# Another order and other tile distances of the pieces in each engine's list of a step

## The chip, the cores and the metric

One Trainium2 chip, all 8 cores; each core runs the same program on its own part of the sequence. The time of an execution is that of the slowest core, in microseconds (us). Engines are TensorE (PE; its weight loads are shown as PEld), VectorE (DVE), ScalarE (ACT), GpSimd (POOL) and SyncE (SP, which issues DMAs). The engines run their own lists of instructions in order and wait for each other on semaphores.

## The reference, cut to what matters

The input is x, (4, 1024, 128) in float32. A single-head causal attention with a residual and a layer norm comes first, then six layers (`DEPTH = 6`) of local attention and a gated feed-forward, each with a residual, then one more residual and layer norm:

```
for i in range(DEPTH):
    x = attn_layer(shift_tokens(x), Wqkv[i], q_scale[i], k_scale[i], Wo[i]) + x
    x = ffn_layer(shift_tokens(x), ln_g[i], ln_b[i], W1[i], b1[i], W2[i], b2[i]) + x
```

`shift_tokens` replaces half of the channels by those of the token before. `attn_layer` projects to q, k and v (16 heads of 64), normalizes q and k per head by their l2 norm, rotates them, and lets every window of 32 tokens see itself and the window before. `ffn_layer` is a layer norm, a product with W1 into a value and a gate part, gelu of the gate times the value, and a product with W2.

## The kernel before

A core holds 640 tokens of one of the four sequences, as five tiles of 128 tokens. Six layers of five tiles make 30 tile numbers, 0 to 29; tile T is tile T mod 5 of layer T // 5. The feed-forward of a layer runs over chunks of tiles (0, 1), (2, 3) and (4).

The work on a tile is cut into pieces, which are Python functions such as `project_k`, `turn_q`, `scores`, `weigh` on PE, `square_k`, `exps`, `copy_v`, `fetch` on ACT, `rotate_k0`, `share`, `top`, `bias` on DVE, `add_k`, `norm_k` on POOL. Each engine has one list of such pieces, written out by hand, and a loop `for s in STEPS` that walks the list once per step s. `at_tile(s - 2, weigh)` means that step s does `weigh` for tile s - 2; `at_chunk(s - 1, centre)` does `centre` for the chunk whose step is s - 1; `at_weights` splits the next layer's weights. So the order of a list and the distances in it set the order in which each engine meets its waits. SP moves v into place (`move_v`) and loads weights; its list is not part of the change.

In this document a step is counted by the tile r whose K is projected in it, and runs from one `project_k` (L619, first of six matmuls) to the next. A chunk's feed-forward runs in the steps with r mod 5 = 4 (tiles 0 and 1 of the layer), 1 (tiles 2 and 3) and 3 (tile 4); steps with r mod 5 = 0 and 2 have none and are called plain here. What a step does, across the engines:

- PE projects q, k, v of tile r (L619 to L621), turns q, k, p and o by transposes (L598), and does `scores` of tile r - 1 (L655, L659), `weigh` and `outputs` of tile r - 2 (L671, L680); for a chunk `mean` (L688), `variance` (L694), `spread` (L701), `up` (L714 to L716) and `down` (L725).
- ACT copies what PE turned (L828, L868), squares k and q (L845, L850), takes the exponentials of tile r - 1 in two halves (`exps`, L894, eight instructions each), copies v (`copy_v`, L874), and starts the next tile's input (`fetch`, L818, L819); for a chunk `gain` (L905, L906) and `gates` (gelu, L913). Exponential and gelu each need their own table, so a chunk costs two table loads.
- DVE rotates (L1036, L1040), sums squares (`sum_k` L1068, `sum_q` L1073), floors them (`floor_k` L1077, `floor_q` L1081), scales k (`scale_k`, L1086), takes the maxima of the scores (`top`, L1092) and from them the bias of the exponentials (`bias`, L1100), totals and shares out (`total` L1111, `share` L1122), adds x (`add_x`, L1127), copies v's second half (L1106), finishes `fetch` (L1016, L1017); for a chunk `shift` (L1133, L1134), `centre` (L1140), `add_eps` (L1145), `diagonal` (L1151), `normed` (L1159), `low_part` (L1164), `hidden` (L1169), `add_y` (L1176).
- POOL takes inverse roots by a power (`norm_k` L472, `norm_q` L477, `deviation` L496), adds the two halves of a rotation (`add_k` L481, `add_q` L485), squares for the variance (`squares`, L490), and splits weights into a high and a low part (L339, called K, Q, W1 and V split).

Waits that matter below: `exps` waits for `bias`; `share` for `weigh`, and `scores` of the next tile for `share`, whose PSUM bank it takes over; the turn of q (`turn_q`, 0) for `copy_v`, 0, two places earlier in a ring of two PSUM banks; `fetch` of tiles 0, 2 and 4 of a layer for the chunk of the layer before that ended in the step just before; `project_k` for `fetch`; `add_q` on POOL for the last rotation of q (`rotate_q1`, L1040).

## Time and profile before

| | before |
|---|---|
| time of 3 runs, slowest core | 683.07 us median (682.84 to 687.04) |
| span of the profiled execution, slowest core | 680.5 us (cores from 678.2 to 680.5) |
| busy PE / DVE / ACT / POOL | 573.6 / 562.1 / 521.1 / 421.2 us |
| the same as a share of the span | 84% / 83% / 77% / 62% |

A page of the profile gives the span, how busy each engine is and which waits are long. The span runs from the first to the last instruction of the slowest core; the time of a run is some us longer. Busy shares are means over the first attention, six layers and an end, and a busy instruction may itself be held up while it counts as busy.

### The profile page before, as it was taken

The page shows a single profiled execution, that of the slowest core. Times are in us where ns is not written, and L with a number is a line of the kernel's source. Part 1 is how long each engine was busy: PE and PEld are TensorE (multiplying, and loading weights), DVE is VectorE, ACT ScalarE, POOL GpSimd, SP SyncE. Part 2 cuts the span into 40 slices and gives each one's busy share as a digit, 9 for nine tenths or more (in the row PEclk, how much of TensorE's full clock was granted, in tenths as well). Part 3 has the DMA queues.
Part 4 walks back from the last instruction along what each step waited for, and adds up shares of the span by engine and source line. Part 5 has one row for each costly group of instructions (what it writes and reads, how often), then busy time and mean ns, then how long its engine had stood idle before and what let it go on. Part 6 is the DMA issues. An engine that isn't in the chain of part 4 may idle for free.

```text
span 680.5 us, 18068 instructions; the slowest of 8 cores (678.2 to 680.5 us)
## 1 busy us (share of the span) xinstructions
PE 573.6 (84%) x6585; PEld 463.4 (68%) x6615; DVE 562.1 (83%) x932; ACT 521.1 (77%) x1115; POOL 421.2 (62%) x204
## 2 busy tenths in 40 slices
PE   5776788989889979889789888899888889889784
PEld 2554667767677757677667677777677777677673
DVE  0867788989988989998989898988898988989443
ACT  3534878979879979889979789979788879788731
POOL 7637676676676675766665776766675765656201
PEclk9987799989989999999999999999899999999975
DMA  8222323253432242433243333253323222222200
GB/s 222 77 78 67 97 73 87 63 106 79 114 94 66 60 112 73 114 95 73 67 111 87 95 87 75 79 113 98 81 74 75 63 56 71 59 59 53 63 1 19
DMA packets 34592, 55.10 MB, mean 81 GB/s; under 512 B 9806, under 2 KB 14156, under 8 KB 34508
## 3 DMA queue, kind: packets, MB, share of 16 engines
q1 hardware_dynamic: 31258, 50.45, 29.6%
q10 hardware_dynamic: 3250, 3.52, 1.8%
q8 instruction: 54, 0.88, 0.6%
q14 instruction: 30, 0.25, 0.1%
HBM read 22.14 MB, written 0.33 MB: 33 GB/s over the span
## 4 chain that ended last, share of the span: by engine, by line
PE 41%; DVE 29%; issue 14%; POOL 7%; ACT 2%; DVEq 1%; POOLq 0%; ACTq 0%
PE ps L598 9%; PE ps L671 8%; DVE t L1040 6%; PE ps L619 4%; POOL rn L472 4%; DVE t L1036 4%; DVE mx L1092 4%; PE ps L621 4%; PE ps L620 4%; DVE nb L1100 3%; DVE ss L1068 3%; PE ps L680 3%; DVE gl L1169 3%; POOL sqc L490 2%; PE ps L725 2%
## 5 line engine op out<-in xcount | busy, mean ns | idle before, releaser
L894 ACT ACTIVATE prob<-ps,nb,rn 128x64 f32<-128x64 f32 x480 | 149.5, 430 | 24.1 <-DVE nb L1100 23.4
L472 POOL TENSOR_TENSOR rn<-ss,half 128x16 f32<-128x16 f32 x30 | 87.3, 2909 | 87.5 <-DVE ss L1077 87.4
L477 POOL TENSOR_TENSOR rn<-ss,half 128x16 f32<-128x16 f32 x30 | 87.2, 2906 | 21.3 <-DVE ss L1081 21.3
L485 POOL TENSOR_TENSOR t<-t 128x1024 f32<-128x1024 f32 x30 | 71.2, 2373 | 31.6 <-DVE t L1040 31.5
L598 PE MATMUL ps<-ident,t 128*128 128x128 f32 x480 | 72.9, 280 | 18.6 <-ACT vsb L874 15.6
L481 POOL TENSOR_TENSOR t<-t 128x1024 f32<-128x1024 f32 x30 | 74.0, 2466 | 23.2 <-DVE t L1040 23.2
L1036 DVE TENSOR_TENSOR t<-ps,rot 128x1024 f32<-128x1024 f32 x60 | 73.2, 1219 | 17.0 <-ACT sq L845 10.6
L598 PEld LDWEIGHTS ps<-ident,t 128*128 128x128 f32 x480 | 55.1, 142 | 38.7 <-issue 28.8
L1040 DVE TENSOR_TENSOR t<-ps,rot 128x512 f32<-128x512 f32 x120 | 76.7, 680 | 0.0
L868 ACT COPY kpad<-ps 64x512 f32<-64x512 f32 x120 | 69.2, 577 | 2.6 <-PE ps L598 1.1
L659 PE MATMUL ps<-kpad,qT 128*32 128x128 f32 x1920 | 66.6, 281 | 4.4
L619 PE MATMUL ps<-wqk_lo,xs_hi 128*128 128x512 f32 x120 | 57.6, 480 | 6.0 <-DVE xs_lo L1017 6.0
L659 PEld LDWEIGHTS ps<-kpad,qT 128*32 128x32 f32 x1920 | 50.0, 111 | 18.2 <-issue 18.1
L680 PEld LDWEIGHTS ps<-oT,wo 128*128 128x128 f32 x480 | 59.7, 196 | 2.8 <-issue 0.2
L671 PE MATMUL ps<-vbd,pT 128*32 128x128 f32 x1920 | 60.1, 278 | 0.3 <-DVE ysh L1159 0.3
L680 PE MATMUL ps<-oT,wo 128*128 128x128 f32 x480 | 60.1, 280 | 0.0
L671 PEld LDWEIGHTS ps<-vbd,pT 128*32 128x32 f32 x1920 | 52.1, 112 | 11.1 <-issue 11.1
L1100 DVE SCALAR_TENSOR_TENSOR nb<-mx,rn 128x8 f32<-128x8 f32 x60 | 53.8, 896 | 5.9
L828 ACT COPY pT<-ps 128x512 f32<-128x512 f32 x60 | 34.5, 600 | 29.7 <-PE ps L598 29.5
L598 PE MATMUL ps<-ident,on 128*128 128x128 f32 x240 | 39.3, 288 | 18.6 <-DVE on L1122 18.6
L828 ACT COPY oT<-ps 128x512 f32<-128x512 f32 x60 | 35.1, 585 | 20.0 <-PE ps L598 19.4
L621 PE MATMUL ps<-wqk_hi,xs_hi 128*128 128x512 f32 x120 | 50.2, 418 | 0.0
(130 smaller groups left out, 1422.1 us busy)
## 6 DMA issues: line engine op xcount, KB each, us to landing
vbd<-vsb SPq DMA_DIRECT2D x480, 64.0 KB, 2.0
raw<-in_wqkv SPq DMA_DIRECT2D x18, 512.0 KB, 4.0
rot<-in_rot SPq DMA_DIRECT2D x6, 640.0 KB, 4.8
wo<-in_wo ACTq DMA_DIRECT2D x5, 512.0 KB, 4.2
raw<-in_w SPq DMA_DIRECT2D x6, 341.0 KB, 3.3
qk_sc<-in_qk_sc SPq DMA_DIRECT2D x6, 128.0 KB, 6.1
w<-in_w ACTq DMA_DIRECT2D x5, 128.0 KB
t<-in_xT SPq DMA_DIRECT2D x1, 512.0 KB, 3.6
```

What stands on the lines that cost most here:

```text
L472: nc.gpsimd.tensor_tensor(rn[:, T % 2, 1, :], ss[:, T % 2, 1, :], half[:, :], ALU.pow).then_inc(k_norm, 1)
L477: nc.gpsimd.tensor_tensor(rn[:, T % 2, 0, :], ss[:, T % 2, 0, :], half[:, :], ALU.pow).then_inc(q_norm, 1)
L598: mm = nc.tensor.transpose(ps[:, bank, m * P:(m + 1) * P], src[:, o:o + P], ident[:, :])
L619: nc.tensor.matmul(ps[:, bank, :], xs_hi[:, T % 2, :], lo, start=True, stop=False)
L621: return nc.tensor.matmul(ps[:, bank, :], xs_hi[:, T % 2, :], hi, start=False, stop=True)
L659: mm = nc.tensor.matmul(ps[w * WIN:(w + 1) * WIN, 4 + j, (m % 4) * P:(m % 4 + 1) * P], qT[:, T % 2, m, w * WIN:(w + 1) * WIN], kpad[:, m, ...
L671: mm = nc.tensor.matmul(ps[w * WIN:(w + 1) * WIN, 4 + m // 4, (m % 4) * P:(m % 4 + 1) * P], pT[:, m, w * WIN:(w + 1) * WIN], vbd[:, T % 2, ...
L680: mm = nc.tensor.matmul(ps[:, 1, 0:P], wo[:, m, :], oT[:, m, :], start=(m == 0), stop=(m == PAIRS - 1))
L894: e = nc.scalar.activation(prob[:, n * DH:(n + 1) * DH], banks(4, 2)[:, n * DH:(n + 1) * DH], ACT.Exp, bias=nb[:, T % 2, n:n + 1], scale=r ...
L1036: nc.vector.tensor_tensor(by_head(t1[:, g, :]), src, cos, ALU.mult).then_inc(done, 1)
L1040: nc.vector.tensor_tensor(by_head(t2[:, g, :])[:, :, e:e + DH // 2], src[:, :, DH // 2 - e:DH - e], sin, ALU.mult).then_inc(done, 1)
L1100: nc.vector.scalar_tensor_tensor(out=nb[:, T % 2, heads], in0=mx[:, T % 2, heads], scalar=-1.0, in1=rn[:, T % 2, 0, heads], op0=ALU.mult, ...
```

## The change

Each engine's list is written in another order and with other distances; `STEPS` grows from `ALL + 9` to `ALL + 20`, since the lists of DVE and POOL now run 9 and 7 steps behind their numbers. No piece is added or removed, and no piece's own code changes. A constant added to all distances of an engine changes nothing by itself: only the order along each engine counts. `rest_of_first`, the end of the first attention, now stands at the first step on every engine, ahead of all pieces of tile 0 on PE, DVE and ACT.

The core of the diff, for DVE (the other three lists are changed in the same way):

```
...
-                    at_tile(s - 1, rotate_q0)
-                    at_tile(s - 1, rotate_q1)
-                    at_tile(s - 2, top, 0)
-                    at_tile(s - 2, bias, 0)
...
+                    at_tile(s - 9, rotate_q0)
+                    at_tile(s - 10, top, 0)
+                    at_tile(s - 9, rotate_q1)
+                    at_tile(s - 10, bias, 0)
...
```

What moved, at three places. On DVE, in a plain step of layer 2 (tile 12), from `share` to the first `bias`; `on` is the shared-out attention, `t1` and `t2` the rotation's halves, `mx` the maxima, `nb` the bias. Before:

```order
L1122 TENSOR_TENSOR on<-ps,rden 128x1024
L1036 TENSOR_TENSOR t1<-ps,rot0 128x1024
L1040 TENSOR_TENSOR t2<-ps,rot0 128x16x32 x2
L1092 TENSOR_REDUCE mx<-ps 128x8
L1100 SCALAR_TENSOR_TENSOR nb<-mx,rn 128x8
```

And now, at the same place of DVE's program:

```order
L1122 TENSOR_TENSOR on<-ps,rden 128x1024
L1036 TENSOR_TENSOR t1<-ps,rot0 128x1024
L1092 TENSOR_REDUCE mx<-ps 128x8
L1040 TENSOR_TENSOR t2<-ps,rot0 128x16x32 x2
L1100 SCALAR_TENSOR_TENSOR nb<-mx,rn 128x8
```

The maxima moved ahead of the last two instructions of the rotation, so that the bias now follows those directly. Further on in the same step `floor_k` (L1077) and `add_x` (L1127) moved ahead of the second `bias`, and `sum_q` (L1073) moved into the next step, behind `centre` (L1140); `scale_k` (L1086) moved behind `add_eps` (L1145).

On POOL, in the steps 13 and 14 (one-tile chunk, then two-tile chunk), from the chunk's squares on; `wqk_lo1` is what a split of K or Q writes, `rstd` the deviation's result. Before:

```order
L490 TENSOR_TENSOR sqc<-xc 128x128
L496 TENSOR_TENSOR rstd<-var,half 128x1
L477 TENSOR_TENSOR rn<-ss,half 128x16
L339 TENSOR_TENSOR wqk_lo1<-raw,wqk_hi1 128x1024
L481 TENSOR_TENSOR t1<-t1,t2 128x1024
L485 TENSOR_TENSOR t1<-t1,t2 128x1024
L472 TENSOR_TENSOR rn<-ss,half 128x16
L490 TENSOR_TENSOR sqc<-xc 128x256
L496 TENSOR_TENSOR rstd<-var,half 128x2
L477 TENSOR_TENSOR rn<-ss,half 128x16
```

And now, over the same two steps of POOL:

```order
L490 TENSOR_TENSOR sqc<-xc 128x128
L496 TENSOR_TENSOR rstd<-var,half 128x1
L477 TENSOR_TENSOR rn<-ss,half 128x16
L481 TENSOR_TENSOR t1<-t1,t2 128x1024
L485 TENSOR_TENSOR t1<-t1,t2 128x1024
L472 TENSOR_TENSOR rn<-ss,half 128x16
L490 TENSOR_TENSOR sqc<-xc 128x256
L496 TENSOR_TENSOR rstd<-var,half 128x2
L339 TENSOR_TENSOR wqk_lo1<-raw,wqk_hi1 128x1024
L477 TENSOR_TENSOR rn<-ss,half 128x16
```

The Q split moved almost a step later: from between `norm_q` and `add_k` of a one-tile step to right behind the `deviation` of the two-tile chunk. (The W1 split moved from behind `norm_k` to between `add_k` and `add_q` of the same step; the K and V splits kept their places.)

On PE, at the end of the last step of a layer (step 14, two-tile chunk), up to the next layer's K projection; `gl` is the gated hidden part, `wv` are the weights of v. Before:

```order
L725 MATMUL ps<-gl,w2 128x256 x3
L619 MATMUL ps<-wv_lo,xs_hi 128x512
L620 MATMUL ps<-wv_hi,xs_lo 128x512
L621 MATMUL ps<-wv_hi,xs_hi 128x512
L680 MATMUL ps<-oT,wo 128x128 x8
L619 MATMUL ps<-wv_lo,xs_hi 128x512
L620 MATMUL ps<-wv_hi,xs_lo 128x512
L621 MATMUL ps<-wv_hi,xs_hi 128x512
L598 MATMUL ps<-ident,t1 128x128 x4
L619 MATMUL ps<-wqk_lo1,xs_hi 128x512
```

And now, at the same end of the step on PE:

```order
L680 MATMUL ps<-oT,wo 128x128 x8
L619 MATMUL ps<-wv_lo,xs_hi 128x512
L620 MATMUL ps<-wv_hi,xs_lo 128x512
L621 MATMUL ps<-wv_hi,xs_hi 128x512
L725 MATMUL ps<-gl,w2 128x256 x3
L619 MATMUL ps<-wv_lo,xs_hi 128x512
L620 MATMUL ps<-wv_hi,xs_lo 128x512
L621 MATMUL ps<-wv_hi,xs_hi 128x512
L598 MATMUL ps<-ident,t1 128x128 x4
L619 MATMUL ps<-wqk_lo1,xs_hi 128x512
```

`outputs` and the first half of v moved ahead of `down`, which leaves less PE work between `down` and the next `project_k`. On ACT, `copy_v`, 0 moved ahead of `fetch` of tiles 0 and 2, and `gates` 1 and 2 stand behind both copies of o (and every second step `carry_k`, a copy within K's buffer), right ahead of the first `exps`.

## Rows read from the trace of the kernel before

**Rows 1.** The page, part 4: the chain that ended last, by engine.

```profile
PE 41%; DVE 29%; issue 14%; POOL 7%; ACT 2%; DVEq 1%; POOLq 0%; ACTq 0%
```

**Rows 2.** Windows, steps 10 to 14: stretch, length, busy per engine (instructions), granted clock, DMA.

```profile
230.80:250.00 19.20, 15.61 (x199) 11.90 (x198) 18.61 (x26) 15.81 (x37) 14.56 (x7) 1.00 0.46 125
250.00:271.25 21.25, 19.17 (x229) 16.14 (x229) 18.36 (x32) 18.28 (x38) 13.06 (x7) 1.00 0.29 76
271.25:289.25 18.00, 15.38 (x201) 12.26 (x200) 16.31 (x25) 15.02 (x36) 12.39 (x6) 1.00 0.40 108
289.25:309.50 20.25, 17.86 (x226) 14.98 (x227) 18.72 (x34) 17.27 (x37) 14.54 (x8) 1.00 0.31 80
309.50:331.00 21.50, 19.62 (x230) 16.31 (x231) 18.63 (x32) 19.30 (x42) 13.12 (x7) 1.00 0.24 59
```

**Rows 3.** Timeline of DVE, step 11: start, us, instruction, [idle before and its releaser].

```profile
251.04 1.22 DVE L1086 TENSOR_TENSOR t<-t,rn 128x1024 f32<-128x1024 f32 x1
253.43 0.16 DVE L1145 TENSOR_SCALAR var<-ps 128x2 f32<-128x2 f32 x1 [1.17 <-PE ps L694]
254.41 0.43 DVE L1151 TENSOR_TENSOR sqc<-ident,rstd 128x256 f32<-128x256 f32 x1 [0.74 <-POOL rstd L496]
...
259.02 1.21 DVE L1122 TENSOR_TENSOR on<-ps,rden 128x1024 f32<-128x1024 f32 x1
...
261.28 1.28 DVE L1040 TENSOR_TENSOR t<-ps,rot 128x512 f32<-128x512 f32 x2
...
263.42 1.62 DVE L1100 SCALAR_TENSOR_TENSOR nb<-mx,rn 128x8 f32<-128x8 f32 x1
...
268.29 0.16 DVE L1100 SCALAR_TENSOR_TENSOR nb<-mx,rn 128x8 f32<-128x8 f32 x1
268.37 0.17 DVE L1077 TENSOR_SCALAR ss<-ss 128x16 f32<-128x16 f32 x1
...
270.59 0.28 DVE L1016 TENSOR_TENSOR xs_lo<-xT,xs_hi 64x128 fp32r<-64x128 f32 x1
```

**Rows 4.** Timeline of POOL over the same step.

```profile
251.20 1.53 POOL L490 TENSOR_TENSOR sqc<-xc 128x256 f32<-128x256 f32 x1 [0.87 <-DVE xc L1140]
...
262.64 2.38 POOL L485 TENSOR_TENSOR t<-t 128x1024 f32<-128x1024 f32 x1 [1.29 <-DVE t L1040]
268.61 2.90 POOL L472 TENSOR_TENSOR rn<-ss,half 128x16 f32<-128x16 f32 x1 [3.59 <-DVE ss L1077]
```

**Rows 5.** Groups of DVE's instructions by line: xcount | busy us, mean ns | idle before.

```profile
L1100 DVE SCALAR_TENSOR_TENSOR nb<-mx,rn 128x8 f32<-128x8 f32 x60 | 53.8, 896 | 5.9
```

**Rows 6.** Timeline of POOL near the end, where DVE has little to do.

```profile
644.79 0.62 POOL L490 TENSOR_TENSOR sqc<-xc 128x256 f32<-128x256 f32 x1 [9.73 <-DVE xc L1140]
```

**Rows 7.** Timeline of DVE, step 10: `scale_k`.

```profile
231.44 2.45 DVE L1086 TENSOR_TENSOR t<-t,rn 128x1024 f32<-128x1024 f32 x1
```

**Rows 8.** Timeline of POOL, step 10: the W1 split.

```profile
231.15 1.66 POOL L339 TENSOR_TENSOR w_lo<-raw,w_hi 128x682 fp32r<-128x682 f32 x1
```

**Rows 9.** Timeline of PE, step 10: the first turn of o, and the first turn of q.

```profile
240.48 0.66 PE L598 MATMUL ps<-ident,on 128*128 128x128 f32 x4 [2.27 <-DVE on L1122]
...
248.51 0.63 PE L598 MATMUL ps<-ident,t 128*128 128x128 f32 x4 [0.95 <-ACT vsb L874]
```

**Rows 10.** Timeline of ACT, end of step 11: table load, exponentials, fetch, copy of v.

```profile
265.20 1.28 ACT L894 ACT_TABLE_LOAD   x1 [0.80 <-DVE nb L1100]
266.49 2.48 ACT L894 ACTIVATE prob<-ps,nb,rn 128x64 f32<-128x64 f32 x8
268.82 0.31 ACT L818 CAST xs_hi<-xT 64x128 fp32r<-64x128 f32 x1
...
269.47 0.59 ACT L874 COPY vsb<-ps 128x512 f32<-128x512 f32 x1
```

**Rows 11.** Timeline of DVE near the end: first and last instruction of `last_sum` for tiles 2, 3.

```profile
669.19 0.48 DVE L1188 TENSOR_TENSOR xnat<-ps,xnat 128x128 f32<-128x128 f32 x2
...
670.31 0.17 DVE L1196 TENSOR_SCALAR ve<-ag 128x2 f32<-128x2 f32 x1
```

**Rows 12.** Timeline of PE: the first K projection.

```profile
35.35 0.79 PE L619 MATMUL ps<-wqk_lo,xs_hi 128*128 128x512 f32 x1 [5.44 <-DVE xs_lo L1017]
```

More of the change, by code:

```diff
@@ L752, in _ @@
-                    at_chunk(s - 1, up, 2)
-                    at_tile(s - 2, scores, 1)
-                    at_chunk(s - 1, down)
-                    at_tile(s - 1, values, 0)
-                    at_tile(s - 3, outputs)
-                    at_tile(s - 1, values, 1)
-                    at_tile(s - 1, turn_q, 0)
-                    at_chunk(s, mean)
-                    at_tile(s, project_k)
-                    at_tile(s - 2, turn_p, 0)
-                    at_chunk(s, variance)
-                    at_tile(s - 2, turn_p, 1)
@@ L764, in _ @@
-                    at_tile(s, project_q, 0)
-                    at_tile(s - 1, turn_k, 0)
-                    at_chunk(s, spread)
-                    at_tile(s - 1, turn_k, 1)
+                    at_chunk(s, mean)
+                    at_tile(s - 1, turn_q, 0)
+                    at_tile(s, project_k)
+                    at_chunk(s, variance)
+                    at_tile(s, project_q, 0)
+                    at_tile(s - 2, turn_p, 0)
+                    at_chunk(s - 4, last_turn)
+                    at_tile(s - 2, turn_p, 1)
@@ L769, in _ @@
+                    at_tile(s - 2, turn_o, 1)
+                    at_tile(s - 1, scores, 1)
+                    at_chunk(s, up, 2)
+                    at_tile(s - 2, outputs)
+                    at_tile(s, values, 0)
+                    at_chunk(s, down)
+                    at_tile(s, values, 1)
             @block.scalar
@@ L933, in _ @@
+                    at_tile(s + 2, fetch_one_of, 1)
+                    at_tile(s + 2, fetch_one_of, 3)
+                    at_chunk(s + 1, gates, 0)
+                    at_tile(s - 1, copy_o, 0)
+                    at_tile(s - 1, copy_o, 1)
+                    at_tile(s + 1, carry_k)
+                    at_weights(s + 2, round_weights, K_PIECE)
+                    at_chunk(s + 1, gates, 1)
+                    at_chunk(s + 1, gates, 2)
+                    at_tile(s, exps, 0)
                     if s == -3:
@@ L1229, in _ @@
-                    at_tile(s - 2, bias, 0)
-                    at_chunk(s - 1, hidden, 0)
-                    at_chunk(s - 1, hidden, 1)
-                    at_chunk(s - 1, hidden, 2)
-                    at_tile(s, fetch_one_of, 3)
-                    at_tile(s - 1, sum_k)
-                    at_tile(s - 2, top, 1)
-                    at_chunk(s - 1, add_y)
-                    at_tile(s - 2, bias, 1)
-                    at_tile(s - 1, floor_k)
-                    at_tile(s - 1, sum_q)
@@ new lines, in _ @@
+                    if s == -3:
+                        rest_of_first()
+                    at_tile(s - 10, scale_k)
+                    at_chunk(s - 9, diagonal)
+                    at_tile(s - 11, total)
+                    at_chunk(s - 9, normed)
+                    at_tile(s - 11, inverse)
+                    at_tile(s - 10, floor_q)
+                    at_tile(s - 9, rotate_k0)
+                    at_chunk(s - 9, low_part)
+                    at_tile(s - 9, rotate_k1)
+                    at_tile(s - 11, share)
@@ new lines, in _ @@
+                    at_tile(s - 9, rotate_q0)
+                    at_tile(s - 10, top, 0)
+                    at_tile(s - 9, rotate_q1)
+                    at_tile(s - 10, bias, 0)
+                    at_chunk(s - 13, last_sum)
+                    at_chunk(s - 9, hidden, 0)
+                    at_tile(s - 9, sum_k)
+                    at_tile(s - 10, top, 1)
+                    at_chunk(s - 9, hidden, 1)
+                    at_chunk(s - 9, hidden, 2)
+                    at_tile(s - 9, next_rot)
@@ L1247, in first_token @@
+                    at_tile(s - 9, floor_k)
+                    at_tile(s - 11, add_x)
+                    at_chunk(s - 8, shift)
+                    at_chunk(s - 9, add_y)
+                    at_tile(s - 10, bias, 1)
+                    at_tile(s - 8, fetch_one_of, 1)
+                    at_tile(s - 8, fetch_one_of, 3)
+                    at_tile(s - 9, copy_v, 1)
+                    at_tile(s - 8, fetch_one_of, 4)
 def first_token(half):
```

124 lines of the change are left out of this document (49 added, 75 removed).

## The prediction

> **What bounds the kernel now.** I read the chain that ended last first, because a reordering can only win on waits: it lies 41% on PE, 29% on DVE, 14% on issue, 7% on POOL [rows 1]. No engine alone sets the end, and the chain hops between engines several times per step. Then the windows of one whole layer, steps 10 to 14 [rows 2]: the five steps take 19.20, 21.25, 18.00, 20.25 and 21.50 us, 100.2 us together, at full granted clock. In them PE is busy 87.6, DVE 90.6, ACT 85.7 us (sums of the five rows). So even without any wait PE's work alone holds a layer above some 87 us; a better order has at most 12 us of 100 to win, and must feed all three big engines at once.
>
> Next, the two timelines of DVE and POOL in step 11, side by side. Here the reader should see something that "busy" hides. The first `bias` (L1100) works on 8 columns and yet takes 1.62 us, from 263.42 to 265.04 [rows 3]; POOL's `add_q` (L485) runs from 262.64 to 265.02 [rows 4]. DVE is released the moment POOL ends. The group of all 60 biases takes 53.8 us [rows 5]; the second bias of the step takes 0.16 [rows 3], so of 53.8 us some 44 us, 1.5 per step, are this stall. The same happens the other way: `squares` (L490) takes 1.53 us from 251.20 while DVE's `scale_k` runs from 251.04 to 252.26 [rows 3, 4], but 0.62 alone [rows 6]; and `scale_k` takes 2.45 instead of 1.22 us behind a W1 split [rows 7, 8]. So an instruction of DVE with two inputs in SBUF and an add, subtract or multiply of POOL exclude each other, and the first to start wins.
>
> The Trainium skill says the same, SBUF — State Buffer, Who interferes with whom: a DVE instruction with two SBUF inputs contends with a GpSimd instruction that reads SBUF, and the one that issues first holds the shared ports for its whole length. One thing in the trace goes against the breadth of that rule. `norm_k` (L472, a power) reads SBUF from 268.61 to 271.51, and inside it `fetch`'s subtraction (L1016, two SBUF inputs) takes its usual 0.28 us [rows 3, 4]. This matters for the change, which puts the second `bias` behind `floor_k` and so inside `norm_k`; I come back to it as a rival.
>
> **The change part by part.** Nothing is added or removed, so every term is a wait that goes, shrinks or appears.
>
> *Bias ahead of `add_q`.* `add_q` waits for the last instruction of `rotate_q1`. Before, `top` stood between the two, and POOL won by most of a microsecond: rotation over at 262.56, `add_q` from 262.64, bias only at 263.42 [rows 3, 4]. Now the bias is the very next instruction after the rotation. DVE starts an instruction that waits for nothing without a gap, POOL starts 0.08 us after the rotation's end, and the bias lasts 0.16. I take it that the bias wins every time: 1.5 us saved on DVE per step. If it loses, it waits the whole 2.38.
>
> *Plain steps (10 and 12).* Two waits of the chain shrink. PE waited 2.27 us in step 10 for `share` before turning o [rows 9]. `share` takes 1.21 us [rows 3] and starts when `weigh` ends; PE has one turn (about 0.45) to do meanwhile, and a hand-over costs about 0.15 (as from the bias's end at 265.04 to ACT at 265.20 [rows 3, 10]) each way, so at least 1.06 stays; the rest was DVE coming late. That gives 1.2 in step 10, and nothing in step 12, which had less to lose. Behind it the path to the next step goes bias, first `exps`, `copy_v`, turn of q (it waited 0.95 for that copy [rows 9]), next projection. The bias ends 1.57 us earlier there, and ACT is free to follow. Sum: 1.2 + 1.57 less 0.2 for the maxima, which now follow the scores more closely: 2.6 us in step 10, and 1.7 in step 12 (1.57 and a tenth from `mean`, which no longer queues behind the turn of q).
>
> *Chunk steps (11 and 13).* At their start DVE waited 1.17 us for the variance and 0.74 for the deviation [rows 3]. `sum_q` and `scale_k` (1.2 us each) now fill these two holes, and `squares` no longer meets `scale_k`, so the variance comes 0.9 earlier, though `norm_k`, ahead of it on POOL, gives half of that back. But the end of the step is bound by ACT: gates, table load 1.28, exponentials until 268.9 (2.4), copy of v 0.6, `fetch` 0.6, then DVE's part of `fetch`, then `project_k` [rows 10]. The stalled bias (end 265.04) did not cost its whole 1.6 there, since ACT must finish the third gate first; with the new order `up` 2 and its gate come later, behind the second scores, and take back what the bias gains. At the same time PE has `outputs` less to do between `down` and the next projection, so the wait for `fetch`, which was nearly covered, is now open by about 1 us; the wait of `down` for the hidden part closes by as much. I count 0.45 and 0.55 us saved.
>
> *Last step of a layer (14).* The Q split now starts right behind the deviation. `diagonal` (L1151) has two inputs in SBUF and needs that deviation; DVE is inside `scale_k` at that moment, POOL asks for its turn first, and so `diagonal` waits the whole split. Its length is that of the adds of the same shape, 2.4 us. Everything of the chunk and then `share` come later by that, less half a microsecond that was slack: 1.9. With the 0.5 of the other chunk steps and the stalled bias's remainder the step grows by 1.2. If POOL's split does not hold `diagonal`, this step shrinks by 0.7 instead. The other side: before, the W1 split held `scale_k` 1.2 us in step 10 [rows 7], which the new place ends; that is part of DVE's being late, counted above.
>
> *Layer.* Taking starts one after another, as in the timelines (instructions overlap their neighbours by up to 0.1), 2.6 + 0.45 + 1.7 + 0.55 - 1.2 = 4.1 us saved. Adding full printed durations along the same path instead, ACT comes out so full in the chunk steps that only 1.1 remain. The rows lie between the two (ACT's gates start 0.4 to 0.5 apart and print 0.47), so I take the middle, 2.6 per layer.
>
> *Beginning and end.* Before, the first K projection started at 35.35, ahead of the first attention's last part [rows 12]; now it waits for that part, some 6.5 us later, but the work that it interrupted is then done: by the order of both lists the next K projection moves by about 1 us. Layer 0 has, after its first step, three steps without a chunk and one with the split: at the tight price 1.7 + 1.0 + 1.5 - 1.2 = 3.0, at the middle price (2.6 of 4.1) 1.9 saved. Layer 5 has no split at its end: 2.6 + 0.45 + 1.7 + 0.55 + 0.45 = 5.75, at the middle price 3.6 saved. At the very end `last_sum` for tiles 2 and 3 (1.3 us, 669.19 to 670.48 [rows 11]) and the norm of tiles 0 and 1 (0.6) now stand behind the last `add_y`, where nothing covers them, about 1.5 after an overlap; `outputs` ahead of the last but one `down` gives 2 back. Net 0.5 saved.
>
> *Sum.* 4 x 2.6 + 1.9 - 1 + 3.6 + 0.5 = 15.4 us. The profiled span of 680.5 becomes 665.1; the median of the runs lies 2.6 over that span, so 667.7: **668 us**.
>
> **The rivals.**
> - *More is won:* the split does not hold `diagonal`, or does so beside another wait (five times 1.9), and the path runs as tightly as the starts in the timelines (about 1.5 more in each of nearly six layers): 668 - 9.5 - 8 = 650. For it: `diagonal` has never met a split in the trace, and ran at 0.43 beside `norm_q`.
> - *Nothing is won:* ACT becomes the bound, the gates behind two copies and `carry_k` push each chunk step's exponentials, and the bias's gain ends as idle time of DVE. With 1.1 per layer and a smaller gain in the first and last layers the sum is 5 to 7 us, so about 677. For it: ACT's 85.7 of 100.2, and 19.3 of 21.5 in step 14 [rows 2].
> - *Slower, the second bias stalls:* it now follows `floor_k`, which releases `norm_k` of 2.90 us [rows 4]. If the power holds a `SCALAR_TENSOR_TENSOR`, the bias waits until it ends: about 1.5 us of the next step's `exps`, copies and squares in each of the plain steps, 0.7 in each chunk step, 5 per layer and 28 in all: 668 + 28 = 696. It decides as soon as a bias prints over 1 us. By the skill's rule above it would; the unstalled subtraction inside `norm_k` [rows 3, 4] speaks against it.
> - *Slower, the first bias loses the race:* `add_q` starts first and holds it for all of 2.38 us instead of 1.6. The plain steps then lose 2.3 and the chunk steps 1.9 against my forecast: 30 x 2.0 = 60, so 728. The margin is about 0.1 us of issue, but the same in every step.
>
> **How the numbers follow.** A gain of about the forecast 0.45; more 0.15; nothing 0.23; the second bias 0.10; the first bias 0.07. Within 1% is what a measurement of this kernel can hardly tell from no change: 676 to 690. Faster is the first two, 0.60, same 0.23, slower 0.17. The range leaves out the tails: from 652, most of the way to the best case, to 692, short of the two stalls, 17 in 100, and a few below. The forecast alone holds 660 to 676.
>
> **What would show it.** Right: the first bias prints 0.16 in nearly every step, and the group's busy time falls from 53.8 to about 10; `squares` of a two-tile chunk prints about 0.6; DVE's waits ahead of L1145 and L1151 shrink; `diagonal` prints near 2.5 five times, once a layer, with the Q split on POOL over it; plain steps last 16 to 17 us, the last step of a layer over 22. ACT's exponentials follow the third gate without waiting for the bias in chunk steps, and PE waits about 1 us for `fetch` there. Wrong: a bias over 1 us anywhere but beside a split; plain steps at 18 or more; chunk steps over 22 us, which would mean that ACT's order costs more than it hides.

## The result, and the profile after

The changed kernel takes 673.15 us (median of 4 runs), the kernel before 684.64 beside it: ratio 0.9839, 95% interval 0.9802 to 0.9876. (One of the four, 722.71, was slower on one die, as was one of the four in five of the runs below; the ratios leave these out, and without them no median given here would move by more than 0.8 us.) The forecast was 668, range 652 to 692, with faster as the likeliest sign. In the profiled executions the span falls from 680.5 to 670.8: 9.7 us won where the sum had said 15.4. So sign and range hold, and more than a third of the gain is missing. The rest of this document is about where it went, and it turns out that steps of the working missed in both directions.

The page of after, parts 1 and 4: DVE is 35 us less busy than before, PE 5 us more, and on the chain PE and DVE stand at 43% and 19% where they stood at 41% and 29% [rows 1].

```profile
PE 578.9 (86%) x6615; PEld 466.1 (69%) x6615; DVE 526.8 (79%) x932; ACT 519.4 (77%) x1115; POOL 422.9 (63%) x204
...
PE 43%; DVE 19%; issue 13%; POOL 13%; ACT 10%; DMA 1%; SPq 0%; ACTq 0%; DVEq 0%; POOLq 0%
```

The windows of steps 10 to 14, cut at each first `project_k`; the columns are those of [rows 2] (PE, its weight loads, DVE, ACT, POOL, clock, DMA). Four of the five steps are shorter than in [rows 2], the last is 3.1 us longer, and its granted clock is 0.93 where all others have 1.00.

```profile
228.67:245.51 16.84, 15.41 (x198) 12.14 (x199) 14.98 (x24) 15.42 (x36) 12.42 (x6) 1.00 0.46 111
245.51:266.62 21.11, 19.48 (x231) 16.05 (x229) 16.95 (x32) 18.16 (x40) 13.47 (x7) 1.00 0.30 76
266.62:282.89 16.27, 15.06 (x198) 12.22 (x199) 14.46 (x24) 14.59 (x35) 11.56 (x5) 1.00 0.46 120
282.89:302.93 20.04, 18.61 (x229) 15.07 (x228) 17.34 (x36) 17.57 (x39) 13.65 (x7) 1.00 0.23 54
302.93:327.52 24.59, 20.83 (x232) 17.52 (x230) 20.08 (x32) 19.57 (x42) 16.43 (x8) 0.93 0.36 94
```

One layer is a small sample: before, the step of the one-tile chunk varies between 20.2 and 21.8 us from layer to layer, for a reason that is shown below. Taking the mean over layers 1 to 4 of the time from one first `project_k` to the next, in us (the last column comes from an experiment below):

| step (r mod 5) | before | after | difference | forecast, tight price | after with three parts mended |
|---|---|---|---|---|---|
| 0, plain | 19.18 | 16.62 | -2.56 | -2.6 | 16.64 |
| 1, chunk (2, 3) | 21.22 | 21.33 | +0.11 | -0.45 | 21.00 |
| 2, plain | 17.86 | 16.27 | -1.59 | -1.7 | 16.25 |
| 3, chunk (4) | 20.98 | 20.03 | -0.95 | -0.55 | 19.86 |
| 4, chunk (0, 1), last | 21.23 | 24.29 | +3.06 | +1.2 | 20.32 |

The stall that the forecast rested on is gone. All 60 biases take 9.6 us (53.8 in [rows 5]), and `squares` of a two-tile chunk takes 0.61. But the groups by shape show two other waits that [rows 3, 4] did not have: `deviation` (L496) of two tiles now takes 1.55 us, and `diagonal` (L1151) of two tiles 1.32 in the mean.

```profile
L1100 DVE SCALAR_TENSOR_TENSOR nb<-mx,rn 128x8 f32<-128x8 f32 x60 | 9.6, 159 | 0.5
...
L1151 DVE TENSOR_TENSOR sqc<-ident,rstd 128x256 f32<-128x256 f32 x12 | 15.8, 1316 | 7.3 <-POOL rstd L496 7.3
...
L496 POOL TENSOR_TENSOR rstd<-var,half 128x2 f32<-128x2 f32 x12 | 18.6, 1546 | 15.0 <-DVE var L1145 15.0
...
L490 POOL TENSOR_TENSOR sqc<-xc 128x256 f32<-128x256 f32 x12 | 7.3, 612 | 16.4 <-DVE xc L1140 16.3
```

Timeline of DVE in step 11, the answer to [rows 3]:

```profile
247.54 0.16 DVE L1145 TENSOR_SCALAR var<-ps 128x2 f32<-128x2 f32 x1 [0.47 <-PE ps L694]
247.62 1.23 DVE L1086 TENSOR_TENSOR t<-t,rn 128x1024 f32<-128x1024 f32 x1
249.44 0.43 DVE L1151 TENSOR_TENSOR sqc<-ident,rstd 128x256 f32<-128x256 f32 x1 [0.59 <-POOL rstd L496]
...
259.37 0.15 DVE L1100 SCALAR_TENSOR_TENSOR nb<-mx,rn 128x8 f32<-128x8 f32 x1
...
264.83 0.16 DVE L1100 SCALAR_TENSOR_TENSOR nb<-mx,rn 128x8 f32<-128x8 f32 x1
```

And POOL over the same step, the answer to [rows 4]:

```profile
247.78 1.63 POOL L496 TENSOR_TENSOR rstd<-var,half 128x2 f32<-128x2 f32 x1 [0.99 <-DVE var L1145]
...
259.53 2.37 POOL L485 TENSOR_TENSOR t<-t 128x1024 f32<-128x1024 f32 x1 [2.60 <-DVE t L1040]
262.59 2.90 POOL L472 TENSOR_TENSOR rn<-ss,half 128x16 f32<-128x16 f32 x1 [0.69 <-DVE ss L1077]
```

Three readings. The first bias starts at 259.37, and `add_q` only at 259.53: the bias wins. The second bias takes 0.16 in the middle of `norm_k` (262.59 to 265.49): a power does not hold it. But `scale_k` starts at 247.62, the power of `deviation` at 247.78, and this power of 128x2 lasts 1.63 us instead of about 0.7: it ends 0.56 after `scale_k` does.

Now the last step of a layer, step 14. DVE:

```profile
305.03 1.23 DVE L1086 TENSOR_TENSOR t<-t,rn 128x1024 f32<-128x1024 f32 x1
306.85 2.56 DVE L1151 TENSOR_TENSOR sqc<-ident,rstd 128x256 f32<-128x256 f32 x1 [0.59 <-POOL rstd L496]
...
312.60 1.23 DVE L1036 TENSOR_TENSOR t<-ps,rot 128x1024 f32<-128x1024 f32 x1 [1.26 <-PE ps L598]
```

POOL, with the Q split (L339) over `diagonal`:

```profile
305.19 1.62 POOL L496 TENSOR_TENSOR rstd<-var,half 128x2 f32<-128x2 f32 x1 [1.62 <-DVE var L1145]
306.79 2.34 POOL L339 TENSOR_TENSOR wqk_lo<-raw,wqk_hi 128x1024 fp32r<-128x1024 f32 x1
```

PE, `spread` and the eight turns of k, in this step and then in the last step of layer 1:

```profile
309.46 1.22 PE L701 MATMUL ps<-sqc,ones 128*128 128x128 f32 x4 [2.87 <-DVE sqc L1151]
310.48 1.92 PE L598 MATMUL ps<-ident,t 128*128 128x128 f32 x8
```

```profile
211.96 0.71 PE L701 MATMUL ps<-sqc,ones 128*128 128x128 f32 x4 [2.87 <-DVE sqc L1151]
212.51 1.04 PE L598 MATMUL ps<-ident,t 128*128 128x128 f32 x8
```

The two steps have the same wait, and then the same twelve instructions take 2.9 us in one and 1.6 in the other. Windows of PE, 2.8 us from `spread` on, in layers 1, 2, 0 and 3 (length, busy, granted clock), say why:

```profile
212.00:214.80 2.80, 2.80 (x39) 1.00 0.73 200
309.50:312.30 2.80, 2.80 (x13) 0.50 0.75 214
111.80:114.60 2.80, 2.78 (x13) 0.50 0.71 201
408.30:411.10 2.80, 2.80 (x13) 0.50 0.75 198
```

After its rest of 2.87 us TensorE came back at the lower of its two levels (0.50, 1.2 GHz) in four of the five last steps and at the full 2.4 GHz in one; on each of the other seven cores, too, one of the five last steps is at least 1.3 us shorter than the other four. Layer 1, the one at full clock, has a last step of 23.24 us; layers 2, 3 and 4 have 24.58, 24.64 and 24.69. The slow turns of k then make DVE's `rotate_k0` wait 1.26. The busy PE of the page, 5 us above before, is partly this: the same work at half speed. Layer 0's last step is longer still, 25.94 us, because there the clock stayed low for longer; the next windows of layers 0 and 2:

```profile
114.80:117.60 2.80, 2.80 (x35) 0.50 0.41 105
312.60:315.40 2.80, 2.80 (x70) 1.00 0.41 101
```

The kernel before has such stretches too, though layer 2 in [rows 2] has none. Its step of the one-tile chunk lasts 20.28 and 20.24 us in layers 2 and 3, but 21.58 and 21.80 in layers 1 and 4. Windows of PE in layers 1 and 2, from 0.6 to 0.7 us after the step's start (layer 3 is as layer 2, layer 4 as layer 1):

```profile
188.60:191.40 2.80, 2.80 (x12) 0.50 0.30 70
289.70:292.50 2.80, 2.80 (x20) 1.00 0.30 70
```

So most of the 0.95 in the table's fourth row is the clock of the kernel before. With full clock on both sides this step takes 20.26 us before and 20.03 after, 0.23 less.

### The profile page after: what moved, and what is told of

Its sections match the earlier page's. It is cut to its first block, busy times and chain, and to the rows that moved or that the text cites. A ratio compares the mean times of both kernels' runs of the same rounds, so it can differ in the third digit from the quotient of the medians.

```text
span 670.8 us, 18098 instructions; the slowest of 8 cores (664.9 to 670.8 us)
## 1 busy us (share of the span) xinstructions
PE 578.9 (86%) x6615; PEld 466.1 (69%) x6615; DVE 526.8 (79%) x932; ACT 519.4 (77%) x1115; POOL 422.9 (63%) x204
## 4 chain that ended last, share of the span: by engine, by line
PE 43%; DVE 19%; issue 13%; POOL 13%; ACT 10%; DMA 1%; SPq 0%; ACTq 0%; DVEq 0%; POOLq 0%
PE ps L598 9%; PE ps L671 7%; POOL rn L472 6%; PE ps L659 6%; ACT prob L894 4%; POOL rstd L496 4%; DVE t L1040 3%; PE ps L619 3%; DVE mx L1092 3%; DVE ss L1068 3%; PE ps L621 3%; PE ps L620 3%; DVE sqc L1151 3%; DVE on L1122 2%; PE ps L714 2%
## 5 line engine op out<-in xcount | busy, mean ns | idle before, releaser
L485 POOL TENSOR_TENSOR t<-t 128x1024 f32<-128x1024 f32 x30 | 71.0, 2366 | 47.7 <-DVE t L1040 47.7
L598 PE MATMUL ps<-ident,t 128*128 128x128 f32 x480 | 75.6, 293 | 20.3 <-ACT vsb L874 9.6
L481 POOL TENSOR_TENSOR t<-t 128x1024 f32<-128x1024 f32 x30 | 71.4, 2380 | 12.3 <-DVE t L1040 12.0
L659 PE MATMUL ps<-kpad,qT 128*32 128x128 f32 x1920 | 64.9, 276 | 0.0
L671 PEld LDWEIGHTS ps<-vbd,pT 128*32 128x32 f32 x1920 | 53.0, 113 | 12.1 <-issue 10.8
L680 PEld LDWEIGHTS ps<-oT,wo 128*128 128x128 f32 x480 | 56.0, 192 | 3.5 <-issue 3.5
L1092 DVE TENSOR_REDUCE mx<-ps 128x8 f32<-128x512 f32 x60 | 41.1, 685 | 20.4 <-PE ps L659 20.4
L828 ACT COPY pT<-ps 128x512 f32<-128x512 f32 x60 | 32.3, 589 | 27.3 <-PE ps L598 27.3
L620 PE MATMUL ps<-wqk_hi,xs_lo 128*128 128x512 f32 x120 | 48.8, 407 | 0.0
L828 ACT COPY oT<-ps 128x512 f32<-128x512 f32 x60 | 32.2, 590 | 15.3 <-PE ps L598 14.5
```

What stands on the lines that cost most here:

```text
L481: nc.gpsimd.tensor_tensor(t1[:, 1, :], t1[:, 1, :], t2[:, 1, :], ALU.add).then_inc(k_added, 1)
L485: nc.gpsimd.tensor_tensor(t1[:, 0, :], t1[:, 0, :], t2[:, 0, :], ALU.add).then_inc(q_added, 1)
L598: mm = nc.tensor.transpose(ps[:, bank, m * P:(m + 1) * P], src[:, o:o + P], ident[:, :])
L659: mm = nc.tensor.matmul(ps[w * WIN:(w + 1) * WIN, 4 + j, (m % 4) * P:(m % 4 + 1) * P], qT[:, T % 2, m, w * WIN:(w + 1) * WIN], kpad[:, m, ...
L671: mm = nc.tensor.matmul(ps[w * WIN:(w + 1) * WIN, 4 + m // 4, (m % 4) * P:(m % 4 + 1) * P], pT[:, m, w * WIN:(w + 1) * WIN], vbd[:, T % 2, ...
L680: mm = nc.tensor.matmul(ps[:, 1, 0:P], wo[:, m, :], oT[:, m, :], start=(m == 0), stop=(m == PAIRS - 1))
```

## The experiments

**1. The Q split back behind `norm_q`.** It is the part that the forecast charged with the last step.

```diff
-                    at_weights(s - 8, split_weights, Q_PIECE)
                     ...
                     at_tile(s - 7, norm_q)
+                    at_weights(s - 7, split_weights, Q_PIECE)
```

> The changed kernel with one piece back at its old place: the Q split again between norm_q and add_k of the one-tile step, ahead of the last step of a layer. Lock theory (the split holds diagonal in the last step of each layer): L1151 prints at most 0.43 again, the last step of a layer falls from 24.3 to about 21.2 us and the first such step from 25.9 to about 22, so some 15 us less than the changed kernel: about 658. Rival (the split's wait is hidden by other waits of that step, which is long for ACT's sake): less than 3 us gained, 670 or more.

656.84 us, ratio 0.961 (0.9575 to 0.9644). Last steps fall from 24.29 to 21.12, every other kind stays within 0.03, and `diagonal` is back at 0.43:

```profile
L1151 DVE TENSOR_TENSOR sqc<-ident,rstd 128x256 f32<-128x256 f32 x12 | 5.1, 425 | 7.3 <-POOL rstd L496 7.3
```

One line out of four lists takes 16 us, more than the whole change won. A step without hold and clock lasts 21.11, layer 1's with the hold at full clock 23.24, the others about 24.64: the hold costs 2.1, the clock 1.4 on top.

**2. The other way round: before, with the Q split right ahead of `norm_q` of the next step.** It asks who wins when `diagonal` and the split are released by the same end of `deviation`.

```diff
-                    at_weights(s - 3, split_weights, Q_PIECE)
+                    at_weights(s - 4, split_weights, Q_PIECE)
                     at_tile(s - 3, norm_q)
```

> The kernel before with only the Q split moved to the place that the change gives it, right behind the deviation of the two-tile chunk that ends a layer. There floor_q and not scale_k stands between add_eps and diagonal, so DVE is idle when the deviation ends, and it is a race: if the split starts first, L1151 prints about 2.6 five times and the last steps of a layer go from 21.2 to 23.5 or more, 12 to 15 us slower than before, about 698; if diagonal starts first, it prints 0.43, the split waits 0.4 instead, and norm_q behind it comes 2.4 later: less than 5 us slower. Rival (a split in that place is hidden in any case): 2.6 printed, and no more than 3 us slower.

695.12 us, ratio 1.0172 (1.0136 to 1.0207). DVE, then POOL, in a last step:

```profile
320.37 2.57 DVE L1151 TENSOR_TENSOR sqc<-ident,rstd 128x256 f32<-128x256 f32 x1 [0.73 <-POOL rstd L496]
```

```profile
319.64 0.70 POOL L496 TENSOR_TENSOR rstd<-var,half 128x2 f32<-128x2 f32 x1 [0.94 <-DVE var L1145]
320.31 2.35 POOL L339 TENSOR_TENSOR wqk_lo<-raw,wqk_hi 128x1024 fp32r<-128x1024 f32 x1
```

DVE had been idle for 0.73 us and still lost by 0.06: `deviation` ends at 320.34, POOL's own next instruction starts at 320.31 (neighbours overlap a little), `diagonal` at 320.37, and its 2.57 us last until after the split's end at 322.66. The forecast had put the lost race down to DVE being inside `scale_k`; that was not needed. Here `deviation` takes 0.70, since `scale_k` stands ahead of `add_eps`, as it does before. On this core the clock fell in all five last steps, which take 24.63 to 24.69 us. On the other seven cores it fell in some: the last steps without a fall take 23.34 to 23.38, those with one 24.67 to 24.69, and the kernel before takes 21.23. So the hold costs 2.1 and the clock 1.3 here as well. The loss is only 12 us, since the step of the one-tile chunk, which the split has left, falls from 20.26 to 19.26 at full clock.

**3. Is it the clock? PE's rest made shorter.** First half a projection of Q (three matmuls; the expectation's six is a slip) moved ahead of `spread`, in all steps:

```diff
+                    at_tile(s, project_q, 1)
                     at_chunk(s, spread)
                     at_tile(s - 1, turn_k, 0)
                     at_tile(s - 1, turn_k, 1)
-                    at_tile(s, project_q, 1)
```

> The changed kernel with one PE piece moved: the second half of Q's projection (six matmuls, about 1 us) stands ahead of `spread` instead of behind the turn of k; the Q split still holds `diagonal` in the last step of a layer. Theory: the last step costs more than the hold because PE rests 2.87 us there, and in four of five layers comes back at a granted clock of 0.50 (`spread` 1.22 us instead of 0.71, the turn of k late by as much again). With the piece in the rest the rest falls to about 1.9, the clock stays at 1.00, and the four steps of 24.6 become about 23.2, as the one of layer 1 that kept its clock: 673 - 4 x 1.4 = about 667.5. Rival: the clock has no part in it, since DVE is late anyway; then the last steps stay at 24.3 and the time within 1 us of 673.

668.99 us, ratio 0.9789 (0.9773 to 0.9806): most of the expected gain, but not by the whole expected way. The rest fell only to 2.18 us, and the clock still fell in three of the five last steps. The windows of the first four, from `spread` on:

```profile
112.50:115.30 2.80, 2.73 (x56) 1.00 0.60 140
209.70:212.50 2.80, 2.80 (x28) 0.67 0.47 110
308.00:310.80 2.80, 2.73 (x56) 1.00 0.59 133
405.30:408.10 2.80, 2.80 (x12) 0.50 0.50 135
```

Their steps last 23.22, 23.98, 23.27 and 24.61 us: the time follows the clock of these 2.8 us, though the rest is the same in all. Then the rest filled with needless work, in the last step alone:

```diff
+                    if s % TILES == 4:
+                        at_tile(s, project_q, 1)
+                        at_chunk(s, spread)
+                        at_tile(s - 1, turn_k, 0)
+                        at_tile(s - 1, turn_k, 1)
+                    else:
                     ...
                 def project_q(T, j):
                     ...
+                    for again in range(2 if j == 1 and T % TILES == 4 else 0):
+                        project(T, 0, j)
                     project(T, 0, j).then_inc(q_full, 1)
```

> The changed kernel with PE's rest in the last step of a layer filled: there alone the second half of Q's projection stands ahead of `spread` and is computed three times over (twelve matmuls more per such step, twice thrown away, about 1.4 us of needless work; the output stays the same). The Q split still holds `diagonal`. Theory: the half clock after the rest costs 1.35 us in each step that has it; with the rest cut from 2.87 to about 0.8 the granted clock stays at 1.00 in all five steps, `spread` prints 0.71, all last steps last 23.2, and the time is 673.2 - 4 x 1.35 = 667.7, though PE works more. Rival: the clock falls for another reason than the rest, as it fell in three of five steps after 2.18 in the run with one projection moved; then last steps of 24 and more remain, and with the needless work the time is 669 to 674.

668.25 us, ratio 0.9783 (0.9765 to 0.98). PE's rest ahead of `spread` (here L703, two lines further down) is 0.82 us, and the five windows behind it all show 1.00; the timeline and one window:

```profile
306.44 0.71 PE L703 MATMUL ps<-sqc,ones 128*128 128x128 f32 x4 [0.82 <-DVE sqc L1159]
306.99 1.04 PE L598 MATMUL ps<-ident,t 128*128 128x128 f32 x8
```

```profile
306.40:309.20 2.80, 2.68 (x53) 1.00 0.57 121
```

All five last steps take 23.24 to 23.30, as layer 1's did by itself. TensorE does six matmuls more in each (not the twelve of the expectation; the pages count x6651 against x6615) and the kernel is 5 us faster: the half clock was worth that much. `diagonal` is held as before (1.33 us in the mean), so the price of the hold alone is the other 2.1 a step.

**4. The exchange of `top` and `rotate_q1`, taken back alone, and made alone.** The forecast gave it most of the gain. Taken back in the changed kernel:

```diff
                     at_tile(s - 9, rotate_q0)
-                    at_tile(s - 10, top, 0)
                     at_tile(s - 9, rotate_q1)
+                    at_tile(s - 10, top, 0)
```

> The changed kernel with only the maxima behind rotate_q1 again, so that add_q on POOL starts ahead of the first bias. Lock theory: L1100's group goes from about 10 back to over 50 us, plain steps from 16.3 and 16.6 to 18 or more, chunk steps by some 0.5: 12 x 1.7 + 18 x 0.5 = 29 us slower than the changed kernel, about 702. Rival (the gain came from the order on PE and ACT, and DVE's stall had cover): within 5 us of the changed kernel, 678 or less.

690.8 us, ratio 1.0107 (1.0052 to 1.0162); the biases take 59.5 us again. Within this list the exchange is worth 690.8 - 673.15 = 17.7 us, between the 29 of the theory and the 5 of the rival: the stall is back, but the plain steps grow by 0.87 and 1.16 and not by 1.7. Made alone in the kernel before:

```diff
                     at_tile(s - 1, rotate_q0)
-                    at_tile(s - 1, rotate_q1)
                     at_tile(s - 2, top, 0)
+                    at_tile(s - 1, rotate_q1)
```

> The kernel before with one pair exchanged: the maxima ahead of rotate_q1, so that the first bias follows the rotation directly. Lock theory: biases print 0.16, plain steps fall by about 1.5 and chunk steps by 0.5 or less: 15 to 25 us faster than before, 660 to 670, that is as much as the whole change or more. Rival (the bias only pays with the other moves around it): within 5 us of before.

700.87 us, ratio 1.0255 (1.0219 to 1.0291): a clear miss of the theory, and of the rival too. The biases did fall, to 12.1 us, and the kernel lost 18. PE's waits (total, times, longest) have at the head of the list a new one and one that took 5.6 us before:

```profile
PE ps L714 <- DVE t L1040: 24.2, 16, 1.5
PE ps L688 <- DVE ysh L1134: 17.0, 10, 2.7
```

and the second comes from DVE's `fetch` 3, which now meets `add_q`; DVE, then POOL:

```profile
287.10 2.34 DVE L1017 TENSOR_TENSOR xs_lo<-xT,xs_hi 64x128 fp32r<-64x128 f32 x1
```

```profile
286.88 2.41 POOL L485 TENSOR_TENSOR t<-t 128x1024 f32<-128x1024 f32 x1 [2.96 <-DVE t L1040]
```

In the old list `top` now stands ahead of the rotation while its scores come late (PE turns o first), so `rotate_q1` is late too, `up` 2 (L714), which needs the PSUM bank that `rotate_q1` frees, waits for it, and everything behind `add_q` slides until `fetch` runs into it. Behind the wait of 2.7 us the granted clock is 0.50 as well (293.40 to 298.00), so a part of the 18 us is the clock. How much each of these costs was not tested singly. So the same exchange with the three moves that mend these waits, all of which the change makes too: scores 0 ahead of both turns of o, `up` 2 behind scores 1, `fetch` 3 at the end of DVE's step.

```diff
+                    at_tile(s - 2, scores, 0)
                     at_tile(s - 3, turn_o, 0)
-                    at_tile(s - 2, scores, 0)
                     at_tile(s - 3, turn_o, 1)
-                    at_chunk(s - 1, up, 2)
                     at_tile(s - 2, scores, 1)
+                    at_chunk(s - 1, up, 2)
                     ...
-                    at_tile(s, fetch_one_of, 3)
                     at_tile(s - 1, sum_k)
                     ...
                     at_tile(s, fetch_one_of, 1)
+                    at_tile(s, fetch_one_of, 3)
```

> The kernel before with `top`, 0 ahead of `rotate_q1` again, and with the moves that go with it in the changed kernel: on PE the first half of the scores ahead of the turn of o, and `up` 2 behind the second half; on DVE `fetch` 3 at the end of the step, behind `add_q`'s time. Theory: the exchange alone lost 18 us because DVE then waited for scores 0, PE for `rotate_q1` (`up` 2), and `fetch` 3 for `add_q`; with all three mended the stall of the first bias (1.5 a step) turns into a gain, and the time is 665 to 675, ratio near 0.98. Rival: the gain of the changed kernel needs the whole new list (copy of v ahead of `fetch`, `sum_q` and `scale_k` in the holes); then this one stays at 683 or above.

672.71 us, ratio 0.9839 (0.9822 to 0.9855). Four moves on two engines give, as a total, what the whole new list gives. Step by step the two are not alike: here the plain steps of layers 1 to 4 take 18.70 and 17.11 us (16.62 and 16.27 after the change) and the last step 21.08 (24.29). All else in the change, taken together, brought about as much as its Q split took.

**5. Does `scale_k` hold the power of `deviation`?** The Q split mended as in experiment 1, and beside it:

```diff
                     at_tile(s - 10, sum_q)
+                    at_tile(s - 10, scale_k)
                     at_chunk(s - 9, add_eps)
-                    at_tile(s - 10, scale_k)
```

> The changed kernel with the Q split back behind `norm_q` (656.8 us) and, beside it, `scale_k` ahead of `add_eps` on DVE instead of behind it. Theory: `scale_k`, two inputs in SBUF, starts just ahead of the power of `deviation` and holds it, so that the power prints 1.55 us for two tiles instead of the 0.70 of before; with `scale_k` in DVE's wait for the variance the power prints 0.70 again, `diagonal` comes about 0.75 us earlier in the twelve two-tile chunks and at the same time in the six one-tile chunks: 12 x 0.7 = 8, so about 649. Rival: the longer power has another cause, or the end of a chunk step is bound by ACT whatever comes earlier: then the power stays at 1.5, or prints 0.70 and the time stays within 1 us of 656.8.

650.98 us, ratio 0.9522 (0.9506 to 0.9537). The power is back at 0.70 for two tiles and 0.56 for one:

```profile
L496 POOL TENSOR_TENSOR rstd<-var,half 128x2 f32<-128x2 f32 x12 | 8.4, 699 | 19.1 <-DVE var L1145 19.1
L496 POOL TENSOR_TENSOR rstd<-var,half 128x1 f32<-128x1 f32 x6 | 3.3, 558 | 7.9 <-DVE var L1145 7.9
```

The cause of the longer power is shown; the gain was 5.9 us, not 8 (6.6 in the mean over the spans of the eight cores). The last step of a layer won the full amount (21.12 to 20.31), the chunk steps 11 and 13 only 0.3 and 0.2 (21.32 to 21.00, 20.05 to 19.85): there an earlier chunk start ends mostly as waiting, which fits the forecast's view that ACT sets the end of these steps, but that was not tested by itself.

**6. The beginning.** The Q split mended, and `rest_of_first` at the places of before (PE shown; ACT and DVE alike):

```diff
                     at_tile(s, project_q, 1)
+                    if s == 0:
+                        rest_of_first()
                     ...
-                    if s == -3:
-                        rest_of_first()
```

> The changed kernel with the Q split back behind `norm_q` (656.8 us) and, beside it, `rest_of_first` back at the places of before: on PE behind Q's projection of tile 0, on DVE behind the step that rotates k of tile 0, on ACT behind the squares of q of tile 0. It measures the term for the beginning by itself. Forecast's theory: the early projection is given back almost whole in the first step, the new place costs about 1 us; so 655.8, with the first K projection at about 35 and a first step of about 19. Rival: the new place loses more, as the traces of before and after hint (beginning and layer 0 together 129.8 before and 131.2 after, with the bias stall gone): 653 to 655. Other rival: the new place wins, since the projection's work otherwise interrupts the first attention: 658 or more.

655.42 us, ratio 0.9591 (0.9572 to 0.961), against 0.961 for experiment 1, so the time alone tells little; the traces do. The first step of layer 1 comes 124.5 us after the start instead of 126.3, with first steps of 18.4 and 10.7. In the mean over the eight cores it comes 1.4 us earlier (124.7 against 126.1). The new place costs between 1 and 2 us here.

**7. All three mended, and one more.** The Q split, `scale_k` and `rest_of_first` together:

> The changed kernel with three parts mended: the Q split behind `norm_q`, `scale_k` ahead of `add_eps`, and `rest_of_first` at the places of before. Theory: the three act at different places (last step of a layer, start of a chunk's step, beginning), so their gains add: 651.0 - 1.4 = 649.6. Rival: two of them share a wait; then 651 or more.

647.3 us, ratio 0.9479 (0.9462 to 0.9495), the fastest version run. The gains add. By the times the beginning gives more beside `scale_k` than alone, 650.98 - 647.3 = 3.7 us, but that is mostly one core: in experiment 5 the slowest core starts layer 1 at 128.3 us, the other seven at 123.3 to 126.2. In the mean over the cores layer 1 starts 1.1 us earlier (124.2 against 125.3), about as much as in experiment 6. Then, in the same kernel, `total` moved into DVE's wait for the deviation:

```diff
+                    at_tile(s - 11, total)
                     at_chunk(s - 9, diagonal)
-                    at_tile(s - 11, total)
-                    at_chunk(s - 9, normed)
                     at_tile(s - 11, inverse)
                     at_tile(s - 10, floor_q)
+                    at_chunk(s - 9, normed)
```

> As the run with three parts mended, and on DVE `total` ahead of `diagonal` and `normed` behind `floor_q`, so that `total` (1.2 us, an input in SBUF and none from the chunk) fills the 0.7 to 0.8 us for which DVE waits for the deviation in each chunk. Theory: DVE is on the path at this place and about 0.3 us a chunk are won, 5 in all: about 645. Rival: the delay of `diagonal` (0.4) goes straight into `spread` and the turns behind it; then 650 to 655.

653.83 us, ratio 0.9576 (0.9561 to 0.9591): a miss, and the rival was right. `total` takes 1.2 us and the hole has 0.8: from the start of `add_eps` to that of `diagonal` it is now 1.20 us, where it was 0.97 for two tiles and 0.83 for one. So the chunk is late by 0.2 to 0.4, and each chunk step loses 0.2 to 0.3. The filler was longer than the wait, and what waited was on the path.

## Why the prediction was right and wrong, step by step

- *Bias ahead of `add_q`: right.* It wins in every step (no bias takes over 0.21 us). That a turn back of the exchange costs 17.7 confirms its worth within this list. What the prediction did not see is that the exchange alone would have lost 18 us: the gain belongs to four moves together.
- *Plain steps: right in sum (2.56 and 1.59 for 2.6 and 1.7), less so in parts.* With the exchange taken back they last 17.49 and 17.43, so the bias accounts for 0.87 and 1.16, not 1.57. The rest, 1.69 and 0.43, came with the other moves, which were not separated. PE's wait for `share` fell to 0.82, under the 1.06 that the prediction took as a floor.
- *Chunk steps: right in sum (0.84 for 1.0) by luck.* 0.72 of it is the clock of the kernel before in layers 1 and 4; at full clock the two steps won 0.12 together (-0.11 and 0.23). `scale_k`, moved into the hole ahead of `deviation`, held that power for 0.9 us; without this hold the two win 0.22 and 0.40 (last column of the table). What keeps back the rest of the 1.0 was not tested. The prediction had asked whether a power holds DVE, and never whether DVE holds a power. As forecast, the third gate and not the bias ends last on ACT:

```profile
260.71 0.47 ACT L913 ACTIVATE gl<-ps,vec 85x256 f32<-85x256 f32 x1 [1.09 <-PE ps L716]
261.20 1.28 ACT L894 ACT_TABLE_LOAD   x1
262.50 2.47 ACT L894 ACTIVATE prob<-ps,nb,rn 128x64 f32<-128x64 f32 x8
```

- *Last step of a layer: the mechanism right, the size wrong; this term failed.* The hold was forecast and came, five times 2.56 us, at 2.1 a step for the 1.9 in the sum. But the step grew by 3.06, not 1.2. From the runs: without split and without `scale_k`'s hold it would shrink by 0.9 (20.31 against 21.23; forecast 0.7); `scale_k` takes back 0.8; the split's hold adds 2.1; and the half clock after PE's rest adds 1.4 in three of these four layers, about 1.05 in the mean: -0.9 + 0.8 + 2.1 + 1.05 = 3.05. The clock and the held power are the two things that the working lacked: it gave both no term.
- *The middle price, 2.6 a layer instead of 4.1: nearer by luck.* Adding full printed durations said that ACT would eat part of the gain. Four steps of the five won 4.99 together, 4.27 without the clock of before, where the tight price said 5.3 and the middle price 3.8 (2.6 and the 1.2 of the last step). With three parts mended they won 4.77, so about half of the missing 1.0 was the held power and not ACT, and timeline starts were the better measure. Since the last step lost 1.86 a layer more than forecast, the doubt made the sum come out nearer than it deserved: at the tight price it would have been 4 x 4.1 + 3.0 - 1 + 5.75 + 0.5 = 24.65, 15 too much, and the middle price took 9 of these off for a reason that was not the true one.
- *Beginning and end: right in size but for layer 0's last step.* The second K projection comes 0.9 later (forecast 1), the three steps without a chunk in layer 0 win 4.1 (tight price 4.2), its last step loses 4.7 for 1.2, the longer stretch at half clock being 2.7 of it (25.94 against 23.24 in experiment 3); layer 5 with the end wins 3.5 for 4.1.
- *Sum:* +1.5 for the beginning with layer 0, -7.8 for layers 1 to 4, -3.5 for the rest, -9.8 in all, the 9.7 of the spans and a rounding. Of the -7.8, -2.9 is the clock of before in two steps, and +4.2 the clock of after in three.
- *The rivals.* "More is won" named the Q split as its condition and 650 as its price; without the split the kernel takes 656.84. "Second bias stalls" and "first bias loses the race" fell with the rows of step 11 above. "Nothing is won" would have needed plain steps of 18 us.

The Trainium skill (SBUF — State Buffer, Who interferes with whom) says that issue order decides who blocks. The traces agree for adds, subtracts and multiplies of POOL ([rows 3, 4] and experiment 2), and in one direction for its powers: `scale_k`, started 0.16 us ahead, held the power of `deviation` for 0.9 us, while a running power (2.90 us) never held a bias (0.16). By the rule's breadth both would have been held; the measurement decides.

## What to carry to other kernels

When a reordering puts a long two-input operation of POOL right behind an instruction on which DVE waits too, count its whole length into DVE's path, even if DVE is idle; then ask what PE does meanwhile, since a rest of PE can cost again after it ends. Before crediting one exchange with a gain, follow what each moved instruction now waits for (scores, a PSUM bank, the next `fetch`): the same exchange was worth +18 or -18 us by its neighbours. Compare steps at the same granted clock, in several layers: two steps of the kernel before were 1.3 and 1.5 us longer for the clock alone. And to fill a wait, choose work that is shorter than the wait, and look on both engines at what starts beside it.

## What the runs showed of the hardware that was not expected

- *TensorE's clock after a rest.* The granted clock was 0.50 (1.2 GHz) right after a rest of 2.87 us in four of five last steps and 1.00 in one, 0.50 to 0.67 (means over the same 2.8 us, a mix of the two levels where they lie between) after 2.18 us in three of five, and 1.00 after 0.82 us in all five. It cost 1.4 us a step, and superfluous matmuls in the rest won it back. The Trainium skill (TensorE: Matmul & The Clock Gate, Part 1: The HAM clock gate) tells of two states, half speed after idleness and full speed after activity; the two levels here agree. The length of a rest does not settle it alone: in the kernel before the clock fell in layer 1 (188.60 to 191.40) and not in layer 2, behind the same two rests of 0.95 and 0.60 us with a turn of q between them, and it stayed at 1.00 behind the rest of 2.27 us in [rows 9]. Why equal rests ended differently was not settled.
- *A power of POOL gives way but does not hold:* 0.70 us by itself, 1.55 with `scale_k` started just ahead of it.
- *The engine that goes on wins:* with both released by the same instruction, POOL's own next instruction beat an idle DVE by 0.06 or 0.07 us, and `diagonal` was held in each of the five layers of experiment 2; released by an instruction of DVE, DVE's own next one, the bias, beat `add_q` by 0.16 us.
- *An add of POOL holds a small DVE instruction with one input, too:* after the change `floor_k` (L1077, 128x16) runs into `add_q` in the plain steps of layers 1 to 5 and takes 0.75 to 0.77 us there, until 0.03 us after `add_q` ends; elsewhere it takes 0.16 ([rows 3] have 0.17).
